# One maximum over two PSUM banks of scores instead of one for each bank, in the cross-attention loop of a decoder layer

### What is the reference?

```
x = x + self_attention(layernorm(x))
# cross-attention: 16 heads of 64, 1601 keys, model width 128
scores = einsum('bqhd,bkhd->bhqk', q, k) / 8
attn   = softmax(scores, axis=-1)          # needs each row's maximum over 1601 keys
out    = einsum('bhqk,bkhd->bqhd', attn, v) @ Wo + bo + residual
x = x + layernorm(out) * gamma + beta
x = x + ffn(layernorm(x))                  # silu(gate) * up, down
```

### What was edited?

The maximum of bank 0 of head u+1, which VectorE took as its first work of step u, and that of bank 1, taken after the subtraction of the last transposed group of head u-1, are taken by one instruction where that of bank 1 stood. It waits for the second bank's scores, reads two banks of 512 columns each and writes two maxima for each row. Head 0, which stands ahead of the loop, keeps its four single maxima.

```diff
+            def maxima_of_two(u):
+
+                dve.wait_ge(s_mm, CH * u + 2)
+                return dve.tensor_reduce(mx[:, u, 0:2], ps_s[:, 0:2, 0:BANK], AX.X, ALU.max)
+
...
             for u in range(H):
                 more = u + 1 < H
                 j = u // 2 - 2
-                if more:
-                    maximum(u + 1, 0)
                 if u > 0:
                     rest_turned(u - 1, 3)
                 if j >= 0 and u % 2 == 0:
                     inverted = mark(inverse_weights(j))
                 if more:
-                    maximum(u + 1, 1)
+                    maxima_of_two(u + 1)
                 rest_turned(u, 0)
                 if more:
                     exp_bias(u + 1)
```

### Where does the old version spend its time?

The page is one execution under the profiler, slowest core; times in us unless marked ns, Lnnn a source line. Parts: engine busy times, 40 slices in busy tenths (PEclk is TensorE's granted clock), DMA queues, the critical chain, the costliest instruction groups (busy, mean ns, idle before and its releaser), DMA issues.

```text
span 165.7 us, 3648 instructions; the slowest of 8 cores (162.2 to 165.7 us)
## 1 busy us (share of the span) xinstructions
PE 152.2 (92%) x1059; PEld 133.9 (81%) x1059; DVE 111.2 (67%) x284; ACT 96.5 (58%) x272; POOL 28.2 (17%) x39
## 2 busy tenths in 40 slices
PE   3559999998698899999999999999999999999874
PEld 3359777767597687999999999999999999999443
DVE  0345863343987886888977977977977877845532
ACT  0534875323618678677677668668659659664001
POOL 2241678002998200000000000000000000000110
PEclk9965996559999999999999999999999999999999
DMA  4889988100000000000000000000000000000000
GB/s 76 235 285 298 276 213 241 51 0 0 4 0 0 0 0 4 2 0 6 0 0 0 6 0 0 4 0 2 4 0 2 0 4 0 0 4 0 2 0 16
DMA packets 6848, 7.18 MB, mean 43 GB/s; under 512 B 749, under 2 KB 5934, under 8 KB 6830
## 3 DMA queue, kind: packets, MB, share of 16 engines
q1 hardware_dynamic: 6830, 6.96, 15.1%
HBM read 6.89 MB, written 0.07 MB: 42 GB/s over the span
## 4 chain that ended last, share of the span: by engine, by line
PE 80%; DVE 6%; DMA 4%; issue 4%; ACT 2%; POOL 1%; SPq 1%; DVEq 0%; ACTq 0%; POOLq 0%
PE ps_zy L590 19%; PE ps_t L580 14%; PE ps_s L567 7%; PE ps_s L571 7%; PE ps_s L568 7%; DMA w_pq<-in_pq 4%; PE ps_s L590 3%; PE ps_t L413 2%; PE ps_t L478 2%; PE ps_zy L616 2%; PE ps_t L468 2%; PE ps_zy L448 1%; PE ps_s L506 1%; PE ps_s L448 1%; ACT probs L831 1%
## 5 line engine op out<-in xcount | busy, mean ns | idle before, releaser
L842 ACT ACTIVATE pt_hi<-ps_t 128x512 fp32r<-128x512 f32 x64 | 33.1, 517 | 26.3 <-PE ps_t L580 25.3
L1050 DVE TENSOR_REDUCE mx<-ps_s 128x1 f32<-128x288 f32 (+1 forms) x64 | 35.4, 571 | 14.4 <-PE ps_s L571 14.3
L1078 DVE TENSOR_TENSOR pt_lo<-ps_t,pt_hi 128x512 fp32r<-128x512 f32 x64 | 36.3, 583 | 3.7 <-ACT pt_hi L842 3.5
L831 ACT ACTIVATE probs<-ps_s,ebias 128x512 f32<-128x512 f32 (+1 forms) x64 | 37.7, 593 | 0.7 <-DVE ebias L1069 0.6
L580 PE MATMUL ps_t<-ident,probs 128*128 128x128 f32 (+1 forms) x208 | 33.4, 273 | 0.4 <-ACT probs L831 0.4
L580 PEld LDWEIGHTS ps_t<-ident,probs 128*128 128x128 f32 (+1 forms) x208 | 24.8, 140 | 3.7 <-issue 1.1
L567 PE MATMUL ps_s<-ctx_hi,qf_hi 128*128 128x288 f32 (+1 forms) x64 | 25.9, 404 | 0.9 <-ACT probs L831 0.9
L590 PE MATMUL ps_zy<-pt_hi,keys_hi 128*128 128x256 f32 (+1 forms) x91 | 26.3, 289 | 0.0
L590 PE MATMUL ps_zy<-pt_lo,keys_hi 128*128 128x256 f32 (+1 forms) x91 | 26.0, 286 | 0.0
L590 PE MATMUL ps_zy<-pt_hi,keys_lo 128*128 128x256 f32 (+1 forms) x91 | 25.4, 280 | 0.0
L571 PE MATMUL ps_s<-ctx_hi,qf_lo 128*128 128x288 f32 (+1 forms) x64 | 22.2, 347 | 1.5 <-DVE qf_lo L1035 1.5
(11 more groups left out here) (192 smaller groups left out, 243.0 us busy)
## 6 DMA issues: line engine op xcount, KB each, us to landing
ctx_raw<-in_ctx_t SPq DMA_DIRECT2D x1, 800.5 KB, 9.4
keys_raw<-in_ctx_k SPq DMA_DIRECT2D x1, 768.0 KB
w_pk<-in_pk SPq DMA_DIRECT2D x1, 512.0 KB, 5.8
w_pq<-in_pq SPq DMA_DIRECT2D x1, 512.0 KB, 7.2
w_pv<-in_pv SPq DMA_DIRECT2D x1, 512.0 KB, 9.0
w_wo<-in_wo SPq DMA_DIRECT2D x1, 512.0 KB, 10.9
w_wv<-in_wv_t SPq DMA_DIRECT2D x1, 512.0 KB, 11.3
w_po<-in_po SPq DMA_DIRECT2D x1, 512.0 KB, 11.1
```

The lines of the kernel that those rows point to most:

```text
L831: act.activation(probs[:, u % 2, CUTS[c]:CUTS[c + 1]], ps_s[:, c, 0:w], ACT.Exp, bias=ebias[:, u:u + 1], scale=TEMP, accum_out=sums[:, u, ...
L842: act.activation(hi, src, ACT.Copy).then_inc(pthi_done, 1)
L1050: return dve.tensor_reduce(mx[:, u, c:c + 1], ps_s[:, c, 0:chunk_width(c)], AX.X, ALU.max)
L1078: dve.tensor_tensor(lo, src, hi.bitcast(F32), ALU.subtract).then_inc(ptlo_done, 1)
```

### What were the times without the change?

| | |
|---|---|
| time, median of 3 runs | 167.63 us |
| profiled execution: span of the slowest core (core 3) | 165.7 us |
| spans of the 8 cores | 162.2 to 165.7 us |
| TensorE busy, share of the span | 152.2 us, 92% |
| VectorE busy | 111.2 us, 67% |
| ScalarE busy | 96.5 us, 58% |
| chain of waits that ended last: TensorE / VectorE / ScalarE | 80% / 6% / 2% |
| maxima of the score banks, VectorE, line 1050 | 64, 35.4 us busy, 571 ns mean, 14.4 us idle before them |

### What was predicted before the run?

The prediction took TensorE to bound the loop of the heads. Fifteen heads at 0.2 us each are 3.0 us, and 167.6 + 3.0 gives 170.6 us, range 168.5 to 172.8 us.

### Did it help?

Slower: a run takes 2.6% more time than it did.

The kernel with the joint maximum takes 172.0 us (median, 171.72 to 172.62) where the kernel before took 167.81 us in the same comparison: 1.026 times as long, 95% interval 1.023 to 1.029, which is 4.2 us more (1.4 us above the 170.6 us forecast, inside the range of 168.5 to 172.8 us).

What follows compares the result with a forecast made beforehand.

Steps and rivals of the forecast that it cites:

- VectorE's spare time lies early in the step: In the loop of the heads, VectorE idles 0.84 us before bank 0's maximum and 0.25 us before bank 1's.
- Duration and delay: Joint maximum on VectorE: 1,024 columns take about 1.2 us, not 0.69; the subtraction moves from 98.10 to about 98.63.
- two late results hold TensorE up: Later subtraction and bias, with slack close behind, delay the third transposed group's weight loads and the next head's scores.
- of the two waits the larger counts, not their sum: The waits for subtraction and exponential follow each other in one step, so only the larger adds time.
- The cost of a head, 0.1 to 0.3 us, taken as 0.2: TensorE time lost per head in the loop; fifteen heads at 0.2 us give 3.0 us.
- The slack of the subtraction: Subtraction ended at 98.78, third transposed group loaded weights at 99.19: 0.41 us of slack, of which 0.53 us is asked.
- early weight loads might absorb the delay: Rival: TensorE's queue loads weights ahead, both slacks suffice; 167.4 us, no slower. Chances: 0.08 same, 0.04 faster.

### Why was the prediction right, and where a size was off?

**Main cause, shown.** The joint maximum waits for the scores of the second bank, so that the maximum of the first bank no longer runs while they are computed. Two single maxima of which the first waits for both banks took 172.6 us against 167.3 us before; the same two instructions at the same place, each waiting for its own bank only, took 167.06 us, a ratio of 1.0002 (0.998 to 1.002) to the kernel before. One wait makes the difference of 5.5 us. That the instruction is joint even saves a little: it takes 1.14 us up to the next instruction where the two singles take 1.21, and a step takes 6.48 us with it and 6.55 us with them.

**That VectorE's spare time lies early in the step: right.** It idled 0.84 us ahead of the first maximum and 0.25 us ahead of the second. Its busy time fell by 1.6 us and the kernel got 4.2 us slower.

**Duration and delay: right.** About 1.2 us was put down for 1,024 columns and 0.53 us for the delay of what follows; the trace has 1.225 us, and 0.54 us for the subtraction and 0.51 us for the bias.

**That two late results hold TensorE up: right.** TensorE needs VectorE's subtraction of the first transposed group (group 0) for its third group of transposes, because there are two PSUM banks for these. It needs the exponential, which waits for the bias, before it can write the next head's scores into the exponential's bank. With the bias relieved (by maxima of only 2 columns in the last two banks) and the subtraction late, the kernel took 170.4 us; with the subtraction put first and the bias late, 172.5 us; with both relieved, and the joint maximum still there, 167.1 us, as before.

**That of the two waits the larger counts, not their sum: borne out.** The late subtraction alone makes a step of 6.39 us, the late bias 6.52 us, both together 6.48 us, where it was 6.14 us: extra times of 0.25, 0.38 and 0.34 us, and not 0.63 us for both. TensorE is seen to lose time at both places in every other step (0.21 and 0.18 us), which fits if what it waits at the first it need not wait at the second. The 0.38 us is not of the exponential alone: in that kernel TensorE also waited 0.17 us in every other step for the subtraction of the second group, which stands behind the late bias.

**The cost of a head, 0.1 to 0.3 us, taken as 0.2: too small.** This term of the sum was mis-sized. Measured are 0.34 us in a settled step, above that whole bracket, and 4.2 us for 15 heads, 0.28 us each, as the first steps lost less; 3.0 us was forecast. That makes 1.2 us of the 1.4 us by which the likeliest value was too low; the other 0.2 us is the time before, 167.6 us in the sum and 167.81 us in the comparison. The range had been drawn wide enough to hold the result. Three readings were missing; these rows of the kernel before bear on them:

```profile
91.93 0.68 DVE L1078 TENSOR_TENSOR pt_lo<-ps_t,pt_hi 128x512 fp32r<-128x512 f32 x1
...
92.90 0.46 PEld L580 LDWEIGHTS ps_t<-ident,probs 128*128 128x128 f32 x4
...
101.05 0.20 ACT L831 ACTIVATION_READ_ACCUMULATOR probs<-ps_s,ebias 128x1 f32 x1
```

- What the scores waited for in the kernel after was not the exponential but the read-out of its sum behind it, which lasts 0.2 us. In the kernel before, the exponential took 0.68 us from 100.48 and the read-out ran from 101.05 to 101.25, while TensorE loaded weights for the scores at 101.38. The slack there was 0.13 us, not the 0.22 us from the end of the exponential.
- Of the delay of 0.53 us, 0.3 us was passed on to the exponential. But it starts 0.15 us after the bias ends in the kernel after, so a bias that ends at 100.73 lets it begin at 100.88, 0.4 us late. With 0.77 us to the end of the read-out and the 0.12 us that TensorE's load needs after it, the load comes at 101.77 instead of 101.38, an estimate of 0.39 us; with the late bias a step grew by 0.38 us, though not for this alone, as said above.
- The slack of the subtraction was read in one step only, as 0.41 us. In the step before that it was 0.29 us (the subtraction ended at 92.61, the loads came at 92.90), since TensorE has one matmul less in front of these transposes there. With the 0.12 us from release to load, a delay of 0.54 us makes the loads 0.37 us late in the one kind of step and 0.25 us in the other; the chain of waits lost 0.33 and 0.21 us there.

**That early weight loads might absorb the delay, and the time stay at 167.4 us: did not happen.** The loads themselves are what waits. The Trainium skill, TensorE: Matmul & The Clock Gate, section "Architectural detail", says that this engine can pull weight loads ahead of running matmuls. Before, the load at 99.19 began 0.26 us before the matmul ahead of its transposes ended in the chain (99.45), so the trace agrees as to the order. After, the load at 101.37 began 0.01 us before that point (101.38). The transposes ended 0.70 us after the load began before, and 0.66 us after it in the changed kernel: they were not slower, but the 0.25 us by which the load used to run ahead was gone.

### What carries over to other kernels?

When several waits and instructions are joined into one, the joint instruction starts at the last of its inputs; ask first what the early part was doing in the meantime, and compare the slack of each result behind it with the work that is moved, not with the instructions saved. The Trainium skill, VectorE: DVE Perf Modes, section "Rules for kernel authors", says for chained operations to minimize their number, and not to try to fuse them for speed. Here 15 operations fewer, on an engine that was busy 81% of eight heads' time and did not set the pace, came with 4.2 us more, so in this kernel a smaller number was no gain by itself. Read the slack in more than one step of an alternating loop, and up to the instruction that truly gives the release, which here was the read-out of the sum behind the exponential.

### What did the runs show of the hardware?

One reduction over two PSUM banks (128 partitions, 2 x 512 float32 columns) takes 1.225 us, and two of 512 columns take 0.69 us each but start 0.61 us apart: up to the next instruction it is 1.14 us for the joint one and 1.21 us for the two, so joining them saves 0.07 us. Reducing two banks at once was not seen to hold up another engine: with both late results relieved, the loop's step was 6.14 us with it, as it was in the kernel before without it. From the end of a VectorE or ScalarE instruction to a TensorE weight load that waits for it, the traces show 0.11 to 0.12 us, and from the end of the bias to the exponential 0.15 us.
